# A Fourier layer's inverse table with the image row outermost, and its constant row restored by GpSimd

### What is the reference?

```python
x = x + conv_preact(_gn(x))
h = gconv1x1(concat(_gn(x), grid), fc0_w, fc0_b)
for i in range(4):
    h1 = spectral_conv(h, sp_w1[i], sp_w2[i])
    h2 = gconv1x1(h, w_w[i], w_b[i])
    h = h1 + h2
    if i < 3:
        h = gswish(h, betas[i])
h = gswish(gconv1x1(h, fc1_w, fc1_b), betas[3])
x = x + gconv1x1(h, fc2_w, fc2_b)
```

### What does the change do?

The table's free dimensions become image row, strip, pair: `gst[128, YY, 4, 32]`. The 128 weights of an image row are now neighbours, 512 bytes of a partition. So that the copies write that order, the table `inv_row` on the host is ordered with the block innermost (`transpose(0, 2, 1)`), and `inverse_part` gives one pair of operands for each bank: 264 numbers per partition, read in one run and written in runs of three numbers (12 bytes), a pair's three blocks. Parts 0 and 1 are therefore two copies on each engine where they were one.

The spare place for the last turned unit is now the first 16 image rows of `gst`, all 128 numbers of each, so it overwrites the constant of pair 30. GpSimd puts it back once per image, after the last `columns` of layer 2 (the semaphore `columns_transformed`), by adding two small tables that hold 65536 or 0. TensorE waits for that (`ones_back`) in layer 3 ahead of the first L687. What follows is the core of the diff; the numbering of lines in the changed file is some two to six higher at these places.

```diff
-    rows = block_rows().reshape(-1) % H
+    rows = block_rows().transpose(0, 2, 1).reshape(-1) % H
...
-        gst = sb("gst", [128, 4, 32, YY])
+        gst = sb("gst", [128, YY, 4, 32])
...
-        singles.append(gst.rearrange("p s o y -> p s (o y)")[:, :, 0:512].rearrange("p s (x y k) -> p s y x k", x=8, y=2))
+        singles.append(gst[:, 0:16, :, :].rearrange("p a s o -> p (a s o)").rearrange("p (s x y k) -> p s y x k", s=4, x=8, y=2))
...
-            return (bass.AP(gst, NBLK * YY * o, [[128 * YY, 128], [NBLK * YY, b1 - b0], [32 * YY, 4], [1, NBLK * YY]]),
-                    bass.AP(PS, 512 * b0, [[4096, 128], [512, b1 - b0], [NBLK * YY, 4], [1, NBLK * YY]]))
+            return [(bass.AP(gst, NBLK * (o + b), [[128 * YY, 128], [32, 4], [128, YY], [1, NBLK]]),
+                     bass.AP(PS, 512 * (b0 + b), [[4096, 128], [NBLK * YY, 4], [NBLK, YY], [1, NBLK]])) for b in range(b1 - b0)]
...
                         if u == 0:
+                            if lay == LAYERS - 1:
+                                pe.wait_ge(s_one, i + 1)
                             pe.wait_ge(s_gA, (i * 4 + lay) * 3 + 3)
...
-                                                      gst[32 * r:32 * r + MODES, :, :, 2 * u + y].rearrange("p s o -> p (s o)"),
+                                                      gst[32 * r:32 * r + MODES, 2 * u + y, :, :].rearrange("p s o -> p (s o)"),
...
-                    dst, src = inverse_part(t, 0)
-                    nc.scalar.activation(dst, src, ACT.Identity).then_inc(s_gA, 1)
+                    for dst, src in inverse_part(t, 0):
+                        copied = nc.scalar.activation(dst, src, ACT.Identity)
+                    copied.then_inc(s_gA, 1)
...
             V.memset(gst[:, :, :, :], 0.0)
+            V.memset(ones[:, :], 0.0)
...
-                V.memset(gst[32 * r:32 * r + 1, :, 30:31, :], float(PIX))
+                V.memset(gst[32 * r:32 * r + 1, :, :, 30:31], float(PIX))
+                V.memset(ones[32 * r:32 * r + 1, 0:1], float(PIX))
...
-                    dst, src = inverse_part(t, 1)
-                    V.tensor_copy(dst, src).then_inc(s_gD, 1)
+                    for dst, src in inverse_part(t, 1):
+                        copied = V.tensor_copy(dst, src)
+                    copied.then_inc(s_gD, 1)
...
-                for n in range(2):
-                    spread_of(i * 2 + (n + 1))
+                spread_of(i * 2 + 1)
+                pool.wait_ge(s_col, i * 6 + 2 * (LAYERS - 1))
+                full, none = (ones[:, n:n + 1].unsqueeze(2).to_broadcast([128, YY, 4]) for n in range(2))
+                nc.gpsimd.tensor_tensor(gst[:, :, :, 30], full, none, ALU.add).then_inc(s_one, 1)
+                spread_of(i * 2 + 2)
```

More of the change, by code:

```diff
@@ L222, in program @@
         gm = sb("gm", [128, 3, 128]); inside = sb("inside", [128, 9]); flat = sb("flat", [128, 4 * KY])
-        stats = sb("stats", [128, CHUNKS, 6]); mv = sb("mv", [128, 16])
+        ones = sb("ones", [128, 2]); stats = sb("stats", [128, CHUNKS, 6]); mv = sb("mv", [128, 16])
         PS = ctx.enter_context(nc.psum_tensor("PS", [128, 8, 512], F32))
@@ L246, in program @@
         s_fc1 = sem("fc1_done"); s_silu = sem("silu_done"); s_fc2 = sem("fc2_done")
-        s_pad = sem("rows_below_cleared"); s_fcs = sem("fc_weights_saved"); s_fcw = sem("fc_weights_loaded"); s_xr = [sem(f"residual{n}_loaded") for n in range(2)]; s_fo = sem("result_ready"); s_out = sem("result_stored")
+        s_one = sem("ones_back"); s_pad = sem("rows_below_cleared"); s_fcs = sem("fc_weights_saved"); s_fcw = sem("fc_weights_loaded"); s_xr = [sem(f"residual{n}_loaded") for n in range(2)]; s_fo = sem("result_ready"); s_out = sem("result_stored")
         HEAD_MM2, HEAD_X1, HEAD_OUT, HEAD_FO = 2, 2, 1, 2
```

### What did one profiled run look like?

The page is one execution under the profiler, slowest core; times in us unless marked ns, Lnnn a source line. Parts: engine busy times, 40 slices in busy tenths (PEclk is TensorE's granted clock), DMA queues, the critical chain, the costliest instruction groups (busy, mean ns, idle before and its releaser), DMA issues.

```text
span 17143.5 us, 545763 instructions
## 1 busy us (share of the span) xinstructions
PE 16309.9 (95%) x240662; PEld 6489.1 (38%) x240662; DVE 6238.4 (36%) x7495; ACT 11024.1 (64%) x10372; POOL 55.4 (0%) x69
## 2 busy tenths in 40 slices
PE   4999999999999999999999999999999999999999
PEld 2334433344433444333443334443334433344333
DVE  4234432334432344323444233443234433344322
ACT  1766567765576655677556776557765667655677
POOL 0000000000000000000000000000000000000000
PEclk9999999999999999999999999999999999999999
DMA  1111111111111111111111111111111111111111
GB/s 45 42 33 44 38 38 43 36 42 38 42 39 43 36 41 38 40 42 33 44 38 38 45 36 41 38 41 39 45 34 39 40 40 43 33 43 38 38 42 34
DMA packets 512216, 679.42 MB, mean 40 GB/s; under 512 B 90930, under 2 KB 483338, under 8 KB 493718
## 3 DMA queue, kind: packets, MB, share of 16 engines
q1 hardware_dynamic: 507318, 642.77, 14.4%
q10 hardware_dynamic: 2408, 0.28, 0.0%
HBM read 507.45 MB, written 135.27 MB: 37 GB/s over the span
## 4 chain that ended last, share of the span: by engine, by line
issue 88%; PE 11%; DVE 0%; POOL 0%; DVEq 0%; ACT 0%; POOLq 0%; ACTq 0%
PE PS L717 3%; PE PS L732 3%; PE PS L687 1%; PE PS L679 1%; PE PS L618 1%; PE PS L572 1%; PE PS L496 0%; PE PS L601 0%; POOL mv L1150 0%; PE PS L506 0%; PE PS L637 0%; PE PS L597 0%; DVE work L1049 0%; DVEq L1089 0%; DVE work L833 0%
## 5 line engine op out<-in xcount | busy, mean ns | idle before, releaser
L821 ACT ACTIVATE work<-PS 128x512 f32<-128x512 f32 (+1 forms) x8192 | 7939.1, 1021 | 739.5 <-PE PS L717 229.4
L717 PE MATMUL PS<-hmem,fcw 31*128 31x512 f32 x32768 | 4700.4, 643 | 107.0 <-DVE hmem L1134 45.4
L732 PE MATMUL PS<-work,fcw 128*32 128x512 f32 x32768 | 4387.7, 608 | 35.7 <-ACT work L821 34.0
L717 PEld LDWEIGHTS PS<-hmem,fcw 31*128 31x128 f32 x32768 | 1285.4, 183 | 3499.9 <-ACT work L821 3361.3
L814 ACT ACTIVATE hmem<-PS 128x2048 f32<-128x2048 f32 x1056 | 1983.1, 1878 | 711.5 <-PE PS L687 711.5
L1077 DVE STREAM_TRANSPOSE work<-hmem 128x2048 f32<-128x2048 f32 x864 | 1997.4, 2312 | 498.1 <-ACT hmem L814 452.6
L687 PEld LDWEIGHTS PS<-invc,gst 24*128 24x128 f32 x22528 | 1506.7, 330 | 1228.3 <-issue 1225.1
L687 PE MATMUL PS<-invc,gst 24*128 24x256 f32 x22528 | 1945.9, 459 | 3.5 <-issue 3.4
L793 ACT ACTIVATE gst<-PS 128x528 f32<-128x528 f32 (+1 forms) x384 | 200.9, 539 | 2614.3 <-PE PS L597 1589.7
L732 PEld LDWEIGHTS PS<-work,fcw 128*32 128x32 f32 x32768 | 646.9, 108 | 3196.1 <-ACT work L821 3043.0
L1140 DVE SCALAR_TENSOR_TENSOR work<-PS,f2b,work 128x512 f32<-128x512 f32 x224 | 168.2, 751 | 4617.9 <-PE PS L732 4617.9
(11 more groups left out here) (130 smaller groups left out, 8407.9 us busy)
## 6 DMA issues: line engine op xcount, KB each, us to landing
work<-in_x SPq DMA_DIRECT2D x1518, 128.0 KB, 2.5
wspec<-in_spec_w SPq DMA_DIRECT2D x768, 90.0 KB, 2.1
hmem<-x_d SPq DMA_DIRECT2D x128, 528.0 KB
x_d<-work SPq DMA_DIRECT2D x512, 128.0 KB, 3.2
wspec<-in_spec_w SPq DMA_DIRECT2D x768, 60.0 KB, 2.0
fcw<-fcw_d SPq DMA_DIRECT2D x32, 960.0 KB, 5.6
work<-x_d SPq DMA_DIRECT2D x384, 64.0 KB
wspec<-x_d SPq DMA_DIRECT2D x384, 64.0 KB
```

The costliest lines, as they stand in the source:

```text
L717: mm = nc.tensor.matmul(PS[:, fc_bank(p, r), :], f1w[32 * r:32 * r + 31, k, g, :], hmem[32 * r:32 * r + 31, g * PART + u * ROW2:g * PART + ...
L732: mm = nc.tensor.matmul(PS[32 * c:32 * c + 32, 7, :], f2w[:, k, g, :], act[p % 2][:, c * ROW2:c * ROW2 + ROW2], start=kg == 0, stop=final, ...
L821: nc.scalar.activation(act[p % 2][:, strips], PS[:, bank:bank + (3 if rest else 1), :].rearrange("p a b -> p (a b)"), ACT.Silu).then_inc(s ...
```

### What were the times without the change?

| | us |
|---|---|
| median of 3 runs | 17134.89 |
| the runs | 17129.18, 17134.89, 17194.19 |
| span of the profiled execution | 17143.5 |
| TensorE matmul busy | 16309.9 (95%) |
| ScalarE busy | 11024.1 (64%) |
| VectorE busy | 6238.4 (36%) |
| GpSimd busy | 55.4 (0%) |

### Faster or slower?

The edit saved 1.3% of the run time.

Four executions of the changed kernel took 16930.57, 16931.8, 16966.0 and 39280.41 us. The last ran with a mean granted clock of 0.473 and is left out of the comparison. The kernel before took 17132.03 us in the median of its four. The ratio is 0.987, with an interval of 0.9842 to 0.9898: 1.3% faster. The recorded median of all four, 16948.9 us, lies 49 us above the forecast 16900; the median of the other three is the profiled execution's time, and that execution (16931.8 us, span 16930.0) lies 32 us above the forecast; the span fell by 213.5 us where 235 were forecast.

The account below looks back on a forecast made before the run. TensorE was taken to pace the pixel stage, with L687's rounds paced by strided loads. Terms -239 and +4 gave -235 us, a span of 16908 against 17143.5, so a median of 16900 us; range 16850 to 17005.

Parts of the forecast that it names:

- Weights of neighbours: Pixel stage, L687's loads: neighbouring weights shorten loads and rounds, saving 0.17 us in each of 1408 units, -239 us.
- the bound: Pixel stage, upper end of the gain: 0.19 us a unit, -268 us, if the 0.35 us tail also shrinks a little.
- TensorE waits for nobody within the stage: Pixel stage: TensorE sets the pace and ScalarE waits, so all of the -239 us lies on the path.
- The clock, "some 15 us": Whole kernel: some 15 us in the range for a little more or less time at half clock; mean clock 0.983.
- Hand-over and turns: Pixel stage: ScalarE's hand-over keeps 0.12 us spare, VectorE's turns stay ahead of the first columns; both covered, 0 us.
- Rival B: Layers 0 to 2: VectorE's turns take over the pace at 2.31 us a unit; -134 us, 17001 us; chance 0.08.
- Copies: Inverse rows ahead of L679: split pair takes 0.77 us instead of 0.71, open in layers 1 and 3, +4 us.
- Rival D: VectorE between inverse rows and L679: scattered copies are slow; at 1.3 us a copy, 17273 us; chance 0.04.
- GpSimd: Addition restoring the constant ahead of layer 3: takes 1 us, hidden by 16.0 us of cover, 0 us.
- Rival C: L687's loads: the stride does not make them long; only the copies' 4 us remain, 17139 us; chance 0.06.

Follow-up runs that it names:

- the read alone: The kernel before, with only L687's weights read as 128 neighbours of the old table (sums not the reference's): 16896 us median of 4, ratio 0.9874.

### Why was the prediction right, and where it was not?

The direction, the mechanism and the range were right: 16949 and 16932 lie in 16850 to 17005. That the sum came so close was luck in part, since two terms were off in opposite directions.

- *Weights of neighbours*: the mechanism was right, the term too small. Forecast 0.17 us a unit and -239 us, measured 0.21 us and -297 by medians. The loads and rounds gave 0.185 (0.938 to 0.753 us), which I had put at 0.17, and the tail behind the last round 0.03 more (0.353 to 0.324), of which I had only 0.02, and that in the bound. Even the bound, -268, was too tight.
- *"TensorE waits for nobody within the stage"*: true of undisturbed units, wrong in layer 3, where waits for instructions behind the residual's loads, with the half clock behind them, took 32 us before and 59 and 84 us in two traces of the change.
- *The clock, "some 15 us"*: the term that failed. I took the half-clock time of before as given, more or less. It rose from 590 to 686 us in the profiled executions, and the mean clock by execution fell from 0.984 to 0.977 on one chip. At 16 us for each 0.001 that is some 50 us on the first chip and 110 on the other. With the 9 us of the copies, and 11 us by which the stops of layer 3 themselves grew (18.0 to 28.7 us), it makes some 70 of the 84 us that are missing; where the rest went stays open. All this took back most of what the first term had gained beyond the forecast, so that the span came out within 22 us.
- *Hand-over and turns*: covered, as forecast. ScalarE still waits 0.29 us a unit (0.32 forecast), and the first columns start 1.08 us behind the last unit's first load, with no wait for VectorE. Rival B did not come. The turns took 2.28 us instead of 2.31.
- *Copies*: 0.79 us a pair instead of 0.77, and a copy by itself 0.47 instead of 0.43; +0.08 us in layers 1 and 3 instead of +0.06, the scattered write costing 0.02. In layers 0 and 2, which I had called covered, some +0.05 and +0.08 us: the 0.32 us between part 1's copy and L679 were no cover, since L679 moved with the copies when they were split or doubled; what fills them, no run shows. About 9 us in all instead of 4. Rival D's exposure was real (4.97 us with copies twice as long), its price was not.
- *GpSimd*: 0.34 us (I took 1), 16.0 us of cover, no effect when left out.
- *Rival C*, the stride does not matter: refuted by the read alone, and by the runs over different steps.

### What carries over to other kernels?

Keep the weights of a float32 matmul at most two numbers (8 bytes) apart: in these runs a 128-column load took 185 to 191 ns at such steps, 247 at three numbers and 303 to 340 from four on, and that was felt in full where 256 columns stream behind it. When a stage that TensorE paces is made faster, look next at TensorE's idle gaps and at DMA bursts beside it: more than a quarter of the gain was missing here, most of it as clock and as stops in layer 3. Throwaway products in TensorE's idle time, with loads moved out of the stage, saved 0.8% more; part of that the kernel before loses as well, and they were not tried on it. When TensorE stops inside a stage and no wait is named, look at the queue that brings its instructions. Read a stage's medians and its sum apart; the distance between them is clock and stops, not the change.

### What did the runs show of the hardware that was not expected?

- Load time against step is no line: 185, 185, 191, 247, 326, 304, 330, 340, 303, 337 ns for steps 1, 1 (odd start), 2, 3, 4, 5, 8, 11, 16, 22.
- A gap of 1.4 us on TensorE ahead of fc1 was followed by half clock in 26 of 31 images; filling it with two products left none in three kernels.
- 24 loads issued beside a stage held up the packets of 16 KiB that bring TensorE's instructions, up to 10.5 us from one to the next, and TensorE stood still until 1.3 to 1.7 us after the late one had ended.
- Doubling VectorE's copies cost 159 us in waits and 183 us in the pixel stages behind them, with 448 us more of those at half clock (one execution).
